# Splitting expert weights inside the recurrence, extra products while rows load, and first places ahead of graph products

## The diff under test

The weights are split from the copies `wst` and `w2st` in the later 16 groups of the recurrence, one part of two experts a group: ScalarE makes the upper part at step 3, VectorE the lower part at step 7. The reload into `wq` and its splits in routing go. Six products of the identity with the constants run ahead of the first graph products. `places(0)` stands ahead of the graph products of blocks 4 and 5.

```diff
-        wq = ring("wq", NLD, [P, 2, HID])
...
-            def load_expert(e):
-                if e >= NLD:
-                    sp.wait_ge(wlo_ready, e - NLD + 1)
-                sp.dma_start(wq[e % NLD][:, 0, :], io["L1_ffn_W1"][e]).then_inc(wq_loaded[e % NLD], 16)
-                sp.dma_start(wq[e % NLD][:, 1, :].rearrange("p (c d) -> p c d", c=2), io["L1_ffn_W2"][e].rearrange("(c h) d -> h c d", c=2)).then_inc(wq_loaded[e % NLD], 16)
...
                 load(f, f % NLD)
-                if f >= 3 and f % 2:
-                    load_expert(f // 2 - 1)
-            load_expert(E - 1)
...
             mm(logit_b[:, 0:E], betas[:], wr[:], start=True, stop=True).then_inc(brg_ps, 1)
+            for _ in range(6):
+                mm(PB[4][:, 0:C_N], ident, const[:], start=True, stop=True)
             for f in (0, 2):
                 aggregate(f)
                 aggregate(f + 1)
...
             for F in range(NF - 1):
+                if F == 0:
+                    places(F)
                 if F + 2 < NF:
                     aggregate(2 * F + 4)
                     aggregate(2 * F + 5)
-                places(F)
+                if F:
+                    places(F)
...
-            pe.wait_ge(wlo_ready, E)
+            pe.wait_ge(wlo_ready, NGRP // 2)
...
+            def split_upper(it, q4):
+
+                two, c = bass.ds((it - NGRP // 8) * 2, 2), q4 % 2
+                src, dst, by = (wst[:, two, c * P:(c + 1) * P], w1[c][0], gt1[:]) if q4 < 2 else (w2st[:, two, c, :], w2[c][0], tau2)
+                av(dst[:].rearrange("p (e n) -> p e n", n=P)[:, two, :], src, ACT.Copy, scale=by).then_inc(whi_ready, 1)
...
+                        if split and s == 3:
+                            split_upper(it, q4)
...
             four_groups(0, True)
-            with act.Fori(1, NGRP // 4) as it:
+            with act.Fori(1, NGRP // 8) as it:
                 four_groups(it, False)
+            act.wait_ge(powers_ready, 1)
+            with act.Fori(NGRP // 8, NGRP // 4) as it:
+                four_groups(it, False, True)
...
-            split_upper(0)
             for F in range(NF):
...
-                    split_upper(F + 1)
...
+            def split_lower(it, q4):
+
+                two, c = bass.ds((it - NGRP // 8) * 2, 2), q4 % 2
+                src, hi, lo, by = (wst[:, two, c * P:(c + 1) * P], w1[c][0], w1[c][1], gt1[:]) if q4 < 2 else (w2st[:, two, c, :], w2[c][0], w2[c][1], tau2)
+                halves = [a[:].rearrange("p (e n) -> p e n", n=P)[:, two, :] for a in (hi, lo)]
+                dve.wait_ge(whi_ready, it * 4 + (q4 + 1 - NGRP // 2))
+                v.scalar_tensor_tensor(out=halves[1], in0=src, scalar=by, in1=halves[0], op0=ALU.mult, op1=ALU.subtract).then_inc(wlo_ready, 1)
...
+                        if split and s == STEPS - 1:
+                            split_lower(it, q4)
+
+            with dve.Fori(0, NGRP // 8) as it:
+                four_groups(it, False)
+            with dve.Fori(NGRP // 8, NGRP // 4) as it:
+                four_groups(it, True)
...
                     shift(F + 1)
-                split_lower(F)
                 assign(F)
```

More of the change, by code:

```diff
@@ L316, in build @@
         cd_loaded = [sem(f"cd_loaded{i}") for i in range(NLD)]
-        wq_loaded = [sem(f"wq_loaded{i}") for i in range(NLD)]
         out_stored = [sem(f"out_stored{i}") for i in range(4)]
@@ L1050, in _, with four_groups @@
             av(tanh_c[:], alpha[:, 0:1].to_broadcast([P, B]), ACT.Sigmoid)
-            def four_groups(it, once):
+            def split_upper(it, q4):
+                two, c = bass.ds((it - NGRP // 8) * 2, 2), q4 % 2
+                src, dst, by = (wst[:, two, c * P:(c + 1) * P], w1[c][0], gt1[:]) if q4 < 2 else (w2st[:, two, c, :], w2[c][0], tau2)
+                av(dst[:].rearrange("p (e n) -> p e n", n=P)[:, two, :], src, ACT.Copy, scale=by).then_inc(whi_ready, 1)
+            def four_groups(it, once, split=False):
                 for q4 in range(4):
@@ L1129, in router_tanh @@
                 av(th[F % 2][:], hdif[F % 2][:], ACT.Tanh).then_inc(th_ready, 1)
[L1131 to L1140, removed]
             for f in range(4):
@@ L1374, in fill, with four_groups @@
                     ins.then_inc(x_aggr, 1)
-            with dve.Fori(0, NGRP // 4) as it:
+            def split_lower(it, q4):
[4 more added lines that the diff above has]
+                v.scalar_tensor_tensor(out=halves[1], in0=src, scalar=by, in1=halves[0], op0=ALU.mult, op1=ALU.subtract).then_inc(wlo_ready, 1)
+            def four_groups(it, split):
                 for q4 in range(4):
@@ L1473, in assign @@
                     v.tensor_reduce(slot[n][:], place[:].rearrange("p q i -> p i q"), AXX, ALU.add).then_inc(slot_ready, 1)
[L1475 to L1483, removed]
             dve.wait_ge(brg_ps, 1)
```

## What the kernel has to compute

```python
x = x + _L0_gnn_ref(_layernorm(x), adj, ...)
x = x + _L0_ffn_ref(_layernorm(x), ...)      # 256 steps: gates from h @ V, h_new = o * tanh(c_new)
x = x + _L1_gnn_ref(_layernorm(x), adj, ...)  # (norm_adj + alpha I) @ x @ W.T + b
x = x + _L1_ffn_ref(_layernorm(x), ...)      # top 2 of 8 experts: gelu(xn @ W1[e] + b1[e]) @ W2[e] + b2[e]
```

## Where the time went without the edit

| | before |
|---|---|
| median of 3 runs | 919.6 us (917.7 to 922.8) |
| profiled execution, its own time | 919.76 us |
| its span in the profile | 918.0 us |
| TensorE, VectorE, ScalarE, GpSimd busy | 81%, 67%, 47%, 33% |

### One profiled run, no edit

The page is one execution under the profiler, slowest core; times in us unless marked ns, Lnnn a source line. Parts: engine busy times, 40 slices in busy tenths (PEclk is TensorE's granted clock), DMA queues, the critical chain, the costliest instruction groups (busy, mean ns, idle before and its releaser), DMA issues.

```text
span 918.0 us, 23497 instructions
## 1 busy us (share of the span) xinstructions
PE 745.0 (81%) x7614; PEld 501.3 (55%) x7614; DVE 619.2 (67%) x3016; ACT 434.7 (47%) x1587; POOL 299.2 (33%) x467
## 2 busy tenths in 40 slices
PE   0995998888787887888888886888637999999994
PEld 0873555545454454445545445666425777777773
DVE  6334777777777777777777772777753777666773
ACT  1123554444544444454454441555414676767662
POOL 5600121232222221221211111367761444444443
PEclk9996555555555555555555557879756999999997
DMA  5990111110111101011011105446222223233320
GB/s 140 179 293 1 30 47 31 42 41 29 40 34 40 40 29 40 30 44 40 29 40 34 40 17 172 141 153 192 88 91 67 83 82 87 84 84 85 89 74 3
DMA packets 78703, 66.69 MB, mean 73 GB/s; under 512 B 8542, under 2 KB 75365, under 8 KB 78613
## 3 DMA queue, kind: packets, MB, share of 16 engines
q1 hardware_dynamic: 71011, 52.65, 21.0%
q0 software_dynamic: 5984, 12.74, 4.0%
q10 hardware_dynamic: 1642, 0.49, 0.2%
HBM read 40.28 MB, written 27.32 MB: 74 GB/s over the span
## 4 chain that ended last, share of the span: by engine, by line
PE 47%; DVE 25%; ACT 16%; issue 7%; POOL 1%; DMA 1%; another core or an unknown queue 1%; SPq 0%; DVEq 0%; POOLq 0%; ACTq 0%
PE pb L760 9%; DVE pb L1384 7%; ACT tanh_c L1062 5%; DVE h L1386 5%; ACT GC L1058 4%; PE pb L956 3%; PE pb L951 3%; PE pb L971 3%; ACT S L1060 3%; PE pb L828 3%; PE pb L792 2%; PE pb L958 2%; PE pb L957 2%; PE pb L973 2%; PE pb L972 2%
## 5 line engine op out<-in xcount | busy, mean ns | idle before, releaser
L760 PEld LDWEIGHTS pb<-h,vp 128*128 128x128 bf16 x3840 | 141.8, 106 | 193.7 <-DVE h L1386 185.8
L760 PE MATMUL pb<-h,vp 128*128 128x32 f16 x3840 | 171.3, 190 | 57.3 <-DVE h L1386 40.9
L647 POOL DMA_INDIRECT out<-outb,out_i x91 | 89.3, 981 | 130.7 <-DVE outb L1557 126.3
L1058 ACT ACTIVATE GC<-pb 128x32 f32<-128x32 f32 x256 | 51.3, 200 | 145.1 <-PE pb L760 145.1
L738 PE MATMUL pb<-xbuf,us 128*128 128x256 f32 x198 | 117.3, 698 | 0.0
L1545 DVE SCALAR_TENSOR_TENSOR glo<-Gl,pw,ghi 128x512 f16<-128x512 f32 x91 | 68.4, 752 | 65.8 <-ACT ghi L1175 65.8
L1384 DVE TENSOR_TENSOR_SCAN pb<-S,GC 128x64 f32<-128x64 f32 x256 | 77.2, 301 | 41.4 <-ACT S L1060 27.5
L1062 ACT ACTIVATE tanh_c<-pb 128x32 f32<-128x32 f32 x256 | 50.5, 197 | 94.2 <-DVE pb L1384 94.2
L1386 DVE SCALAR_TENSOR_TENSOR h<-S,tanh_c 128x32 f16<-128x32 f32 x256 | 49.3, 192 | 67.3 <-ACT tanh_c L1062 67.3
L1169 ACT ACTIVATE Gl<-pb,pw 128x512 f32<-128x512 f32 x91 | 62.5, 687 | 60.6 <-PE pb L958 60.6
L635 POOL DMA_INDIRECT xs_d<-stg,slot x64 | 62.4, 975 | 37.4 <-DVE slot L1473 20.7
(11 more groups left out here) (314 smaller groups left out, 1665.7 us busy)
## 6 DMA issues: line engine op xcount, KB each, us to landing
Xp<-xs_d SPq DMA_DIRECT2D x91, 130.0 KB
adjn<-in_adj SPq DMA_DIRECT2D x32, 256.0 KB, 2.6
x_d<-x2s SPq DMA_DIRECT2D x33, 128.0 KB, 1.8
y_d<-ys SPq DMA_DIRECT2D x33, 128.0 KB, 1.8
yr<-y_d SPq DMA_DIRECT2D x16, 256.0 KB
x2r<-x_d SPq DMA_DIRECT2D x16, 256.0 KB
X<-in_x SPq DMA_DIRECT2D x4, 912.0 KB, 16.1
xs_d<-zrow SPq DMA_DIRECT2D x1, 3640.0 KB, 13.2
```

The costliest lines, as they stand in the source:

```text
L647: pool.indirect_dma_start(out_rows, bass.IndirectOffsetOnAxis(out_i[t % 4][:, 0:1], 0), outb[t % 4][:], None, bounds_check=B * T - 1, oob_ ...
L760: return mm(o, vp[p][:, q, :], h[:], start=False, stop=True, skip_group_check=True)
L1058: av(GC[:, :, 0], g_bank[k][:, cols], ACT.Tanh, scale=1 / SC)
```

## A guess before measuring

Small-step chains across TensorE, ScalarE and VectorE pace the recurrence; routing rounds run from one block's routes to the next. Sum: 0.5 - 1.0 - 1.0 - 1.4 + 4.0, about 1 us: 920.5 us, range 913.5 to 925.5.

## On the chip

The kernel now needs 1.9% more time.

The changed kernel takes 938.8 us (median of 10 runs, 933.6 to 941.2) against 919.3 us before (10 runs): a ratio of 1.0192 (of the means, 937.9 and 920.2), 95% interval 1.0165 to 1.0219. It is slower by about 2%; the forecast was no change, 920.5 us, in a range up to 925.5 us. The profiled execution took 939.09 us, with a span of 937.3 us.

What follows compares the result with a forecast made beforehand.

Steps and rivals of the forecast that it cites:

- the split in the recurrence: Recurrence: 16 splits fit VectorE's 0.43 us wait at a group's last step and ScalarE's room; 0.5 us lost together.
- 1.0 us saved in the last round: Routing, last round: only there do four removed VectorE splits, 0.26 us apiece, lie on the chain; 1.0 us saved.
- a shorter unknown wait: Routing: without 2 MB of reloaded weights, ScalarE's 3.8 us wait for an unknown queue may shrink; 1 us saved.
- The extra products: Before the first graph products: six products raise TensorE's clock sooner but run past the rows' landing; 1.4 us saved.
- Putting the places of the first round ahead of the graph products: Routing, round 0: graph products start behind the places, on an idled TensorE, and delay round 1; 4.0 us lost.

## Looking back

### Why the prediction was wrong

**The main cause was a cost that the sum did not have.** The forecast said that the split in the recurrence costs about nothing, 0.5 us, since VectorE has 0.43 us to spare at the last step of a group. That is the step that failed: the recurrence became 11.7 us longer. The slack was rightly read: with the same 16 splits in loops of half the length the recurrence ended at 549.04 us against 548.97 before, and the kernel took 927.9 us. But the change also gave VectorE a second, longer copy of a long loop body, and at each jump back of that loop the engine waited for code: 2.5 us at once and 1.0 us a step later, three times, while the queue that carries its code moved 21 packets instead of 2 from 300 to 560 us. Two more runs isolate it. The kernel before with its loop merely written twice, no split in it, took 931.7 us (ratio 1.0116); with 13 tiny memsets in its single loop, 944.7 us (ratio 1.0247), with 23.6 us of waits at seven jumps. The timeline of before shows busy and idle time of instructions; how little more code would make the loop wait is not in any row of it, and the forecast put nothing for it.

**Taking the splits out of routing, the eight rounds behind the recurrence, was counted as 1.0 us saved in the last round; routing became 8.5 us longer.** The place of that 1.0 us was right but it was mis-sized: from the scan of the last round's routes to the reduction that makes its slots it is 2.10 us after and 2.40 before, 0.3 us saved, as VectorE now waits 0.67 us for TensorE's places instead. The loss is another thing. Without the splits ScalarE stands for 4.5 to 4.7 us in the fourth round, and VectorE for 2.6 to 4.1 us, behind products of TensorE whose signal comes late; in the changed kernel a stop of 2.7 us follows in the last round. With short loops and the split moved alone the kernel took 929.0 us (ratio 1.0080, 1.0038 to 1.0122); with the reload put back 926.5 us (1.0060, 1.0037 to 1.0082); with reload and splits put back 920.8 us (1.0014, 0.9989 to 1.0038). So the loss goes with the splits that were removed, and putting back the reload alone does not repair it. TensorE's two parts alone took 923.3 us (1.0023, 0.9994 to 1.0052), which is not told from nothing. Why less work takes longer stays open. A wait for code is not what these stops share: in the changed kernel a 16 KB block of code arrived within the 4.5 us stop, but the 4.6 us stop with the reload put back, and the 4.7 us stop with the split moved alone, have no code packet in them. With short loops, reload and splits put back, but each split cut to one column, the kernel took 922.4 us (1.0055, 1.0028 to 1.0083), which rules out neither the missing work nor the place of the code. Of the size, too, one trace is a poor judge: routing took 143.9 to 148.7 us in four traces with its own work unchanged, and 146.1 to 153.7 in five without the splits.

**The 1 us counted for a shorter unknown wait did not come.** The 3.8 us of before were read as ScalarE waiting for an unknown queue. By the kernel's code it waited there for TensorE's transposes, whose semaphore went up at 606.36 us; the loads that the change removes were not what it waited for. ScalarE's wait at the same place is 2.98 us after and 3.27 before, from one round's scan to the next it is 15.8 us after and 15.9 before, and the chain has two new stops, of 4.5 us and 2.7 us.

**The extra products were mis-sized, on the good side.** The six products of the identity were forecast to run past the landing of the rows and still give 1.4 us. They took 5.93 us and ended 1.25 us before the rows came; the granted clock was 0.50 from 562 to 564 us and 1.00 from 566 to 568, from TensorE's lower level (1.2 GHz) to its upper one (2.4 GHz). The first projection began 13.5 us after the recurrence instead of 15.6, and the first round's scan came 2.7 us sooner.

**Putting the places of the first round ahead of the graph products lost, by the mechanism forecast, but less.** 4.0 us were forecast; from round 0 to round 1 it is 16.9 us instead of 14.0, 2.9 us lost: TensorE idles 4.20 us for the routes and then does 5.34 us of graph products, which begin at a granted clock of 0.50 (592.6 to 595.0 us). Gain and loss cancel by round 1 in this trace.

The stages of the two profiled executions differ by 11.7 us in the recurrence, 8.5 in routing and -0.9 in the pages. That they add up to the 19.3 us between the spans is by construction; shown by runs of their own are the cause of the 11.7 us, and for routing only what its loss goes with.

### What to carry to other kernels

Before a loop body of an engine is lengthened or copied, look at the queues that carry code: this kernel's loop moved no code between its passes, and a dozen more instructions, or the same body at another place, ended that and made the recurrence 3.1 to 3.9 us longer for each jump back. Loops of half the body kept the work and lost the cost. Work taken off an engine that is not on the chain is not worth its busy time, and has to be timed: here removing it cost some 0.5% (ratio 1.0060 without the splits, 1.0014 with them; their work and their instructions went together). And a difference of a few microseconds in one stage is not read from one trace each: it takes the medians of many runs.

### What the runs showed of the hardware

At a jump back in its loop over the recurrence VectorE waited for no code, or for 3.4 to 4.2 us of it (23.6 us for seven jumps, 12.7 us for three); nothing between was seen. The same body stalled as a second loop and not as a first; with 13 more instructions it stalled as a first too. A refilled pass moved five packets of 8 KB on the code queue. In the fourth round of the kernel with the reload alone TensorE's semaphore for its transposes went up 3.9 us after the end that the profile models for them (634.18 against 630.3 us); the engine that waits for it then shows a stop with no releaser. Without routing's split operations (they started 0.26 us apart on VectorE and 0.29 us apart on ScalarE, most of them off the chain) the kernel was slower by the medians: 926.5 us without them, 920.8 us with them. Why is not shown.
